# Iterated inverse of the landmark kernels: two products per combination joined in one of 128 columns, and the product with K formed once

## The chip, the cores and the metric

The kernel runs on one core of a Trainium2 chip. The metric is the device time of one execution in microseconds (us); the kernel before was run three times: 1388.27, 1389.30 and 1391.72 us, median 1389.3 us. All data is 32 bit floating point.

## The reference, cut to what matters

The program is a tower of layers (a tokenizer, a convolution and memory layer, a Nystrom attention, three expert layers, a test time training layer, a softmax attention). The change is inside the Nystrom attention of layer 1, where twelve heads of four images each need an inverse of a 64 by 64 matrix:

```python
def iterative_inv(K, n_iter=6):
    I = jnp.eye(K.shape[-1], dtype=K.dtype)
    denom = jnp.max(jnp.sum(K, axis=-2), axis=-1)[..., None, None]
    V = jnp.swapaxes(K, -1, -2) / denom
    for _ in range(n_iter):
        KV = K @ V
        V = 0.25 * V @ (13.0 * I - KV @ (15.0 * I - KV @ (7.0 * I - KV)))
    return V
...
SV = kernel1 @ iterative_inv(kernel2) @ (kernel3 @ V)
```

The start value is K transposed over a number, so A = K V starts as K times K transposed over that number, a symmetric matrix. Each new V is the old V times a polynomial in A, called R below, so each new A is the old A times that polynomial, and stays symmetric; R is symmetric too.

## The kernel before, in words

The program is a row of stages. Each stage is one block in which every engine has its own list of instructions, and all engines meet at its end. `nystrom_attention` (L1148) runs the stages of the attention; `nystrom_landmark_kernel` (L1222) leaves K transposed in `nys_KT` and the start values of V and V transposed in `nys_inv` and `nys_invT` (L1321 and L1322, both by DVE), `nystrom_invert` (L1475) does the six iterations, and `nystrom_apply` (L1557) uses only V transposed.

There are 48 matrices. Two of them share the 128 partitions (rows 0 to 63 and 64 to 127), which makes 24 combinations (`COMBOS`) of 64 columns each. A matmul of one matrix uses a 64 by 64 tile of TensorE, at position (0, 0) for the upper and (64, 64) for the lower one, in turn (L1518 to L1521). The 24 combinations form three groups of 8. A job is one product of one group: 16 matmuls, which fill one PSUM bank of 512 columns. In fp32 each matmul is two weight loads and two matmul records in the trace, so a job is 32 records. After a job one other engine takes the bank: ACT copies and scales (L1530), DVE subtracts from a multiple of the identity (L1541, called from L1548 for the first polynomial step and from L1553 for the others).

The order of the jobs is written out by hand (L1491 to L1494) and is the order of all engines: for each iteration A for groups 0, 1, 2; then C for the three groups; then E; then, group by group, V and VT. In the last iteration V is left out. A is K V, C and E are the two products with A in the polynomial, V is the new inverse and VT its transpose:

```python
products = {"A": (c.KT, c.V, "s"), "C": (A, R, "v"), "E": (A, R, "v"),
            "V": (c.VT, R, "s"), "VT": (R, c.VT, "s")}
```

The letter says who takes the product, "s" for ACT and "v" for DVE. An A job waits until ACT has taken V of the same group of the iteration before (L1507), a C job until DVE has formed 7I - A (L1509), an E job until DVE has taken C (L1511), V and VT until DVE has taken E (L1513). Banks are handed out in turn from eight (`Jobs.bank`), and a job waits until the job eight places before it has been taken (`bank_free`). ACT and DVE take jobs in the order of the list; on DVE the three steps 7I - A of an iteration stand ahead of the three C steps. No DMA is issued in the stage.

Of the kernel before, what the change touches and what calls it, by code (L numbers as in the profile page):

```python
# [24 lines left out]
P = 128  # L25
# [11 lines left out]
LM = 64  # L37
# [66 lines left out]
@contextmanager  # L104
def stage(nc, names):

    scope = ExitStack()
    made = {n: scope.enter_context(nc.semaphore(n + f"_{nc.get_next_instruction_name()}")) for n in names.split()}
    for sem in Used.sems:
        nc.gpsimd.sem_clear(sem)  # L110
    with nc.Block() as block:
        yield block, made
    if Used.scope is not None:
        Used.scope.close()
    Used.scope, Used.sems = scope, [made[n] for n in names.split()]
# [1024 lines left out]
COMBOS = B * PAIRS  # L1140
# [7 lines left out]
def nystrom_attention(c):  # L1148
    nc = c.nc
    with ExitStack() as mem:  # L1150
        def sb(name, shape):
            return mem.enter_context(nc.sbuf_tensor(name, shape, F32))
        c.Vtok = sb("nys_Vtok", [P, NT, D])
        c.k1T = sb("nys_k1T", [P, PAIRS, T])
        c.W = sb("nys_W", [P, COMBOS, HD])
        c.QL, c.KL = sb("nys_QL", [P, HG, B * LM]), sb("nys_KL", [P, HG, B * LM])
        with ExitStack() as early:
            c.QT, c.KTok = c.sb("nys_QT", [P, HG, T], early), c.sb("nys_KT_feat", [P, HG, T], early)
            nystrom_project(c)
            nystrom_token_kernels(c)  # L1160

        c.KT, c.V, c.VT = (sb(n, [P, COMBOS, LM]) for n in ("nys_KT", "nys_inv", "nys_invT"))
        nystrom_landmark_kernel(c)
        nystrom_invert(c)
        nystrom_apply(c)
# [309 lines left out]
def nystrom_invert(c):  # L1475

    nc = c.nc
    G, ITERS, BANKS = 3, 6, 8
    PER = COMBOS // G
    half_rows = [slice(0, LM), slice(LM, P)]  # L1480
    with ExitStack() as mem:
        def sb(name, shape):
            return mem.enter_context(nc.sbuf_tensor(name, shape, F32))
        A = sb("inv_A", [P, COMBOS, LM])
        R = sb("inv_rest", [P, COMBOS, LM])
        eyes = sb("inv_eyes", [P, 3, LM])

        products = {"A": (c.KT, c.V, "s"), "C": (A, R, "v"), "E": (A, R, "v"),
                    "V": (c.VT, R, "s"), "VT": (R, c.VT, "s")}
        order = []  # L1490
        for it in range(ITERS):  # L1491
            last_names = ("VT",) if it == ITERS - 1 else ("V", "VT")
            for names in (("A",), ("C",), ("E",), last_names):
                order += [((name, g, it), products[name][2]) for g in range(G) for name in names]  # L1494
        with stage(nc, JOB_SEMS + "eyes_ready rest_ready") as (block, s):
            jobs = Jobs(c, s, order, list(range(BANKS)))

            def group(m, g):
                return m[:, PER * g:PER * g + PER, :].rearrange("p c l -> p (c l)")

            @block.tensor
            def _(pe):
                for key, _ in order:
                    name, g, it = key
                    jobs.bank_free(pe, key)
                    if name == "A" and it:
                        pe.wait_ge(*jobs.taken(("V", g, it - 1)))  # L1507
                    if name == "C":
                        pe.wait_ge(s["rest_ready"], it * G + g + 1)  # L1509
                    if name == "E":  # L1510
                        pe.wait_ge(*jobs.taken(("C", g, it)))  # L1511
                    if name in ("V", "VT"):
                        pe.wait_ge(*jobs.taken(("E", g, it)))  # L1513
                        if it:
                            pe.wait_ge(*jobs.taken(("VT", g, it - 1)))
                    lhsT, rhs, _ = products[name]
                    bank = jobs.bank(key)
                    for i in range(PER):  # L1518
                        for half, r in enumerate(half_rows):
                            last = pe.matmul(bank[r, i * LM:(i + 1) * LM], lhsT[r, PER * g + i, :], rhs[r, PER * g + i, :],  # L1520
                                             start=True, stop=True, tile_position=(LM * half, LM * half))  # L1521
                    last.then_inc(s["product_ready"], 1)

            @block.scalar
            def _(act):
                for key in jobs.by("s"):
                    name, g, it = key
                    act.wait_ge(*jobs.ready(key))
                    dst, scale = {"A": (A, 1.0), "V": (c.V, 0.25), "VT": (c.VT, 0.25)}[name]
                    nc.scalar.mul(group(dst, g), jobs.bank(key), scale).then_inc(s["scalar_took"], 1)  # L1530

            @block.vector
            def _(dve):
                for i, a in enumerate((7.0, 15.0, 13.0)):
                    for half, r in enumerate(half_rows):
                        nc.vector.tensor_scalar(eyes[r, i, :], c.ident[r, r], a, None, ALU.mult).then_inc(s["eyes_ready"], 1)
                dve.wait_ge(s["eyes_ready"], 6)

                def minus(out, product, eye):

                    return nc.vector.scalar_tensor_tensor(out, product, -1.0, eyes[:, eye, :].unsqueeze(1).to_broadcast(  # L1541
                        [P, PER, LM]), ALU.mult, ALU.add)

                for it in range(ITERS):
                    for g in range(G):
                        z = slice(PER * g, PER * g + PER)
                        dve.wait_ge(*jobs.taken(("A", g, it)))
                        minus(R[:, z, :], A[:, z, :], 0).then_inc(s["rest_ready"], 1)  # L1548
                    for name in ("C", "E"):
                        for g in range(G):  # L1550
                            z = slice(PER * g, PER * g + PER)
                            dve.wait_ge(*jobs.ready((name, g, it)))
                            minus(R[:, z, :], jobs.bank((name, g, it)).rearrange("p (c l) -> p c l", c=PER),  # L1553
                                  {"C": 1, "E": 2}[name]).then_inc(s["vector_took"], 1)
# [1173 lines left out]
def first_layers(c):  # L2728
    gated_convolutions(c)
    entangled_ffn(c)  # L2730
    nystrom_attention(c)
# [236 lines left out]
```

## Time and profile before

| | before |
|---|---|
| runs, median (lowest to highest) | 1389.3 us (1388.27 to 1391.72) |
| the profiled execution, its own time | 1385.39 us |
| its span in the profile | 1383.6 us |
| PE (matmul) busy | 1047.0 us, 76% of the span, 8821 instructions |
| PEld (weight load) busy | 828.0 us, 60% |
| DVE busy | 573.9 us, 41% |
| ACT busy | 387.1 us, 28% |
| POOL busy | 221.7 us, 16% |
| mean granted TensorE clock | 0.830 of 2.4 GHz |

The profile is that of one execution. A busy share is the mean over many stages, so it doesn't say what one stage waits for; the rows further down do. In the trace a time in us is counted from the start of the span, PE is the matmul part of TensorE, PEld its weight loads, DVE the vector engine, ACT the scalar engine, POOL GpSimd. The trace's names for the tiles here: `nys_KT`, `nys_inv` (V), `nys_invT` (V transposed), `inv_A`, `inv_rest` (R), `inv_eyes` (the multiples of the identity). Where a matmul's two operands are given, their order is not that of the code.

### The profile page before, as it was taken

The numbers are of one execution on the slowest core, as the hardware profiler recorded it, in microseconds if no ns is written. First come the engines' busy times: TensorE is split into PE (matmuls) and PEld (weight loads), VectorE is DVE, ScalarE is ACT, GpSimd is POOL, SyncE is SP. The second block draws the span as 40 slices with busy tenths as digits, with TensorE's granted clock in tenths as the row PEclk, the third lists the DMA queues.
The fourth block names the chain that finished last, engine by engine and source line by source line (L and its number), as shares of the span: only waits on it lengthen the run. The fifth ranks groups of instructions, "written<-read, shape, count | busy, mean of one in ns | idle before, by whom it ended". The sixth has DMA issues, their size and how long they took to land. (4 is left out here: it accounts for less than half of the span.)

```text
span 1383.6 us, 22245 instructions
## 1 busy us (share of the span) xinstructions
PE 1047.0 (76%) x8821; PEld 828.0 (60%) x8821; DVE 573.9 (41%) x1399; ACT 387.1 (28%) x863; POOL 221.7 (16%) x216
## 2 busy tenths in 40 slices
PE   7887887807978558994399948945997889617994
PEld 7475575403645458984299925434996455516994
DVE  0674944574225865445122246241223355521222
ACT  0534533202324312321044321121221334502221
POOL 0101960111000000021422200002222000131221
PEclk9898898757995778996599969956999789757998
DMA  9400000210020000007654349305443720016443
GB/s 371 111 1 1 1 1 2 46 31 16 0 67 0 0 1 4 4 4 149 184 181 156 108 123 208 59 1 177 149 152 94 152 52 1 1 37 200 143 153 107
DMA packets 55638, 112.43 MB, mean 81 GB/s; under 512 B 6536, under 2 KB 36608, under 8 KB 55408
## 3 DMA queue, kind: packets, MB, share of 16 engines
q1 hardware_dynamic: 39456, 86.80, 22.7%
q0 software_dynamic: 5856, 13.20, 2.8%
q10 hardware_dynamic: 10224, 11.01, 2.6%
q8 instruction: 71, 1.16, 0.3%
q14 instruction: 31, 0.25, 0.1%
HBM read 91.08 MB, written 19.91 MB: 80 GB/s over the span
## 5 line engine op out<-in xcount | busy, mean ns | idle before, releaser
L1957 PE MATMUL psum<-moe_w,moe_hidden 128*128 128x192 f32 x552 | 99.5, 331 | 0.0
L251 PE MATMUL psum<-ident,normed 128*96 128x128 f32 (+1 forms) x168 | 36.6, 356 | 72.3 <-DVE normed L242 57.3
L1957 PEld LDWEIGHTS psum<-moe_w,moe_hidden 128*128 128x128 f32 x552 | 88.6, 190 | 2.9
L2033 DVE TENSOR_SCALAR moe_rows<-psum 128x192 f32<-128x192 f32 x46 | 16.5, 358 | 169.0 <-PE psum L1957 169.0
L1906 POOL DMA_INDIRECT returned_rows<-moe_rows,moe_goes_to x46 | 48.8, 1060 | 189.6 <-DVE moe_rows L2033 189.6
L1942 PE MATMUL psum<-moe_rowsT,moe_w 128*128 128x128 f32 x552 | 72.5, 283 | 8.5 <-ACT moe_rowsT L1982 8.3
L1942 PEld LDWEIGHTS psum<-moe_rowsT,moe_w 128*128 128x128 f32 x552 | 70.2, 199 | 9.8 <-ACT moe_rowsT L1982 8.7
L251 PEld LDWEIGHTS psum<-ident,normed 128*96 128x96 f32 (+1 forms) x168 | 22.6, 163 | 84.4 <-DVE normed L242 44.8
L2018 DVE COPY moe_w<-experts_w 128x1158 f32 (+1 forms) x46 | 35.0, 763 | 51.5 <-issue 29.2
L2004 ACT ACTIVATE moe_hidden<-psum,moe_w 128x128 f32<-128x128 f32 x138 | 38.1, 375 | 61.8 <-PE psum L1947 61.8
L1926 PE MATMUL psum<-ident,moe_rows 128*128 128x128 f32 x46 | 15.1, 327 | 48.2 <-DMA moe_rows<-block_rows 48.2
L1957 PE MATMUL psum<-switch_w,switch_hidden 128*128 128x192 f32 x276 | 49.7, 331 | 0.0
L1957 PEld LDWEIGHTS psum<-switch_w,switch_hidden 128*128 128x128 f32 x276 | 44.3, 190 | 1.4
L1947 PE MATMUL psum<-moe_rowsT,moe_w 64*128 64x128 f32 x552 | 44.6, 296 | 0.0
L2033 DVE TENSOR_SCALAR switch_rows<-psum 128x192 f32<-128x192 f32 x23 | 8.2, 358 | 82.2 <-PE psum L1957 82.2
L1999 ACT ACTIVATE switch_hidden<-psum 128x384 f32<-128x384 f32 x46 | 20.1, 488 | 79.5 <-PE psum L1947 79.5
L233 ACT ACTIVATE rstd<-mv,eps 128x2 f32<-128x2 f32 x56 | 16.2, 294 | 90.3 <-DVE mv L227 90.3
L1999 ACT ACTIVATE moe_hidden<-psum 128x384 f32<-128x384 f32 x46 | 20.1, 488 | 73.6 <-PE psum L1947 73.6
L1906 POOL DMA_INDIRECT returned_rows<-switch_rows,switch_goes_to x23 | 25.2, 1095 | 95.9 <-DVE switch_rows L2033 95.9
L2602 DVE TENSOR_REDUCE att_negmax<-psum 128x4 f32<-128x1024 f32 x24 | 29.2, 1224 | 24.2 <-PE psum L2544 16.4
L1947 PEld LDWEIGHTS psum<-moe_rowsT,moe_w 64*128 64x128 f32 x552 | 35.6, 193 | 5.7 <-issue 0.4
L370 PE MATMUL psum<-convw,patches 128*128 128x128 f32 x256 | 31.0, 287 | 9.7 <-DMA patches<-patches_dram 9.7
(463 smaller groups left out, 2349.0 us busy)
## 6 DMA issues: line engine op xcount, KB each, us to landing
moe_w<-moe_w_dram SPq DMA_DIRECT2D x46, 576.0 KB, 3.8
switch_w<-switch_w_dram SPq DMA_DIRECT2D x23, 576.0 KB, 3.8
block_rows<-zero_row SPq DMA_DIRECT2D x3, 2219.5 KB, 13.4
experts_w<-moe_w_dram SPq DMA_DIRECT2D x2, 2304.0 KB, 19.5
experts_w<-moe_w_dram SPq DMA_DIRECT2D x6, 768.0 KB, 23.6
experts_w<-switch_w_dram SPq DMA_DIRECT2D x1, 4608.0 KB, 35.5
experts_w<-switch_w_dram SPq DMA_DIRECT2D x3, 1536.0 KB, 39.0
patches<-patches_dram ACTq DMA_DIRECT2D x8, 512.0 KB, 11.9
```

The lines of the kernel that those rows point to most:

```text
L233: self.c.nc.scalar.activation(self.rstd[:, 0, z], self.mv[:, z, 1], ACT.Sqrt, bias=self.eps).then_inc(self.s["norm_std"], 1)
L251: last = pe.transpose(jobs.bank(key)[0:n, i * P:(i + 1) * P], self.XN[:, 2 * q + i, lo:lo + n], self.c.ident[:, :])
L370: last = pe.matmul(c.bank[t][:, 0:DT], patches[:, k, t * P:(t + 1) * P], convw[:, k, :], start=(k == 0), stop=(k == STEPS - 1))
L1906: nc.gpsimd.indirect_dma_start(c.returns, at, xs[:, b, 1:1 + D], None).then_inc(soft["returned"], 16)
L1942: pe.matmul(banks[half][:, i * P:(i + 1) * P], r1[u][:, m * P:(m + 1) * P], xT[:, b % RINGX, 0, :], start=(i == 0), stop=False, skip_group ...
L1947: last = pe.matmul(banks[half][:, i * P:(i + 1) * P], r1[u][r, FF + i * P:FF + (i + 1) * P], xT[r, b % RINGX, 1, :], start=False, stop=(i ...
L1957: last = pe.matmul(c.bank[2 * u][:, 0:D], hid[b % 2][:, m, :], r2[b % RING2][:, m, :], start=(m == 0), stop=(m == FT - 1))
L1999: last = nc.scalar.activation(hid[b % 2][:, 3 * half:3 * half + 3, :].rearrange("p m n -> p (m n)"), src[:, 0:HALF], func)
L2004: last = nc.scalar.activation(hid[b % 2][:, m, :], src[:, i * P:(i + 1) * P], func, bias=r1[u][:, FF + HALF + m:FF + HALF + m + 1])
L2018: nc.vector.tensor_copy(r1[b % RING][:, 0:width], c.wres[:, 0:E, 0:width][:, e, :]).then_inc(s["w1_copied"], 1)
L2033: nc.vector.tensor_scalar(xs[:, b, 1:1 + D], c.bank[2 * (b % RING)][:, 0:D], 1.0, None, ALU.mult).then_inc(s["outputs_taken"], 1)
L2602: nc.vector.tensor_reduce(dst, two_banks(("s", j)).rearrange("p x (i k) -> p x i k", i=TPB), AX.X, ALU.max, negate=True).then_inc(s["vecto ...
```

## The change

A and V transposed of a combination now stand side by side in one tile, `AV` of 2 times 64 columns per combination. The product with K (job A) is made in the first iteration alone. Jobs A (from the second iteration on), V and VT are replaced by `next`, which has R as its stationary operand and the 128 columns of A and V transposed as its moving one, and so gives the next A and the next V transposed at once. Both are scaled by 0.25. A `next` job is half a group, 4 combinations, or 8 matmuls of 128 columns, which again fill a bank. In the last iteration a job V of 64 columns forms V transposed. ACT takes A, `next` and V; DVE does what it did, with A read from the joint tile.

```diff
@@ nystrom_attention
-        c.KT, c.V, c.VT = (sb(n, [P, COMBOS, LM]) for n in ("nys_KT", "nys_inv", "nys_invT"))
+        c.KT, c.V = (sb(n, [P, COMBOS, LM]) for n in ("nys_KT", "nys_inv"))
+        c.AV = sb("nys_power_and_invT", [P, COMBOS, 2, LM])
+        c.VT = c.AV[:, :, 1, :]
@@ nystrom_invert
+    HALF = PER // 2
...
-        A = sb("inv_A", [P, COMBOS, LM])
         R = sb("inv_rest", [P, COMBOS, LM])
         eyes = sb("inv_eyes", [P, 3, LM])
-
-        products = {"A": (c.KT, c.V, "s"), "C": (A, R, "v"), "E": (A, R, "v"),
-                    "V": (c.VT, R, "s"), "VT": (R, c.VT, "s")}
-        order = []
+        A, AV = c.AV[:, :, 0, :], c.AV
+
+        order = [(("A", g, 0), "s") for g in range(G)]
         for it in range(ITERS):
-            last_names = ("VT",) if it == ITERS - 1 else ("V", "VT")
-            for names in (("A",), ("C",), ("E",), last_names):
-                order += [((name, g, it), products[name][2]) for g in range(G) for name in names]
+            for name in ("C", "E"):
+                order += [((name, g, it), "v") for g in range(G)]
+            if it < ITERS - 1:
+                order += [(("next", 2 * g + x, it), "s") for g in range(G) for x in range(2)]
+            else:
+                order += [(("V", g, it), "s") for g in range(G)]
...
                 for key, _ in order:
                     name, g, it = key
+                    bank = jobs.bank(key)
                     jobs.bank_free(pe, key)
-                    if name == "A" and it:
-                        pe.wait_ge(*jobs.taken(("V", g, it - 1)))
                     if name == "C":
                         pe.wait_ge(s["rest_ready"], it * G + g + 1)
                     if name == "E":
                         pe.wait_ge(*jobs.taken(("C", g, it)))
-                    if name in ("V", "VT"):
+                    if name == "next":
+                        pe.wait_ge(*jobs.taken(("E", g // 2, it)))
+                    if name == "V":
                         pe.wait_ge(*jobs.taken(("E", g, it)))
-                        if it:
-                            pe.wait_ge(*jobs.taken(("VT", g, it - 1)))
-                    lhsT, rhs, _ = products[name]
-                    bank = jobs.bank(key)
-                    for i in range(PER):
+                    for i, co in enumerate(combos_of(key)):
                         for half, r in enumerate(half_rows):
-                            last = pe.matmul(bank[r, i * LM:(i + 1) * LM], lhsT[r, PER * g + i, :], rhs[r, PER * g + i, :],
-                                             start=True, stop=True, tile_position=(LM * half, LM * half))
+                            at = (LM * half, LM * half)
+                            if name == "next":
+                                last = pe.matmul(bank[r, i * P:(i + 1) * P], R[r, co, :], AV[r, co, :, :].rearrange("p w l -> p (w l)"),
+                                                 start=True, stop=True, tile_position=at)
+                            else:
+                                lhsT, rhs = {"A": (c.KT, c.V), "C": (A, R), "E": (A, R), "V": (R, c.VT)}[name]
+                                last = pe.matmul(bank[r, i * LM:(i + 1) * LM], lhsT[r, co, :], rhs[r, co, :],
+                                                 start=True, stop=True, tile_position=at)
                     last.then_inc(s["product_ready"], 1)
...
-                    dst, scale = {"A": (A, 1.0), "V": (c.V, 0.25), "VT": (c.VT, 0.25)}[name]
-                    nc.scalar.mul(group(dst, g), jobs.bank(key), scale).then_inc(s["scalar_took"], 1)
+                    if name == "next":
+                        ins = nc.scalar.mul(AV[:, z, :, :].rearrange("p c w l -> p (c w l)"), jobs.bank(key), 0.25)
+                    else:
+                        out, scale = {"A": (A, 1.0), "V": (c.VT, 0.25)}[name]
+                        ins = nc.scalar.mul(out[:, z, :], jobs.bank(key).rearrange("p (c l) -> p c l", c=PER), scale)
+                    ins.then_inc(s["scalar_took"], 1)
...
-                        dve.wait_ge(*jobs.taken(("A", g, it)))
+                        dve.wait_ge(*jobs.taken(("next", 2 * g + 1, it - 1) if it else ("A", g, 0)))
                         minus(R[:, z, :], A[:, z, :], 0).then_inc(s["rest_ready"], 1)
```

## Rows read from the trace of the kernel before

**Rows 1.** The page: busy time of the engines; below, 40 slices of the span.

```profile
PE 1047.0 (76%) x8821; PEld 828.0 (60%) x8821; DVE 573.9 (41%) x1399; ACT 387.1 (28%) x863; POOL 221.7 (16%) x216
...
PE   7887887807978558994399948945997889617994
```

**Rows 2.** Stretches of the stage, one per iteration but for the first and last.

```profile
core 0: us, PE busy (x) PEld busy (x) DVE busy (x) ACT busy (x) POOL busy (x), PEclk, DMA share, GB/s
523.50:528.10 4.60, 4.08 (x77) 4.11 (x78) 1.83 (x7) 0.96 (x2) 0.00 (x0) 0.50 0.00 0
528.10:542.60 14.50, 14.50 (x503) 14.50 (x502) 6.09 (x10) 5.61 (x10) 0.00 (x0) 1.00 0.02 5
542.60:556.70 14.10, 14.10 (x488) 14.10 (x485) 6.11 (x9) 5.37 (x9) 0.00 (x0) 1.00 0.02 5
...
598.20:609.80 11.60, 10.66 (x358) 10.53 (x354) 6.08 (x9) 3.58 (x6) 0.00 (x0) 1.00 0.02 4
609.80:631.00 21.20, 15.88 (x192) 12.24 (x192) 11.61 (x38) 5.71 (x15) 7.58 (x3) 0.91 0.01 1
```

**Rows 3.** Waits, 523 to 612 us: engine, line, releaser: total us, times, longest.

```profile
DVE inv_rest L1541 <- ACT inv_A L1530: 38.8, 18, 7.0
ACT nys_inv L1530 <- PE psum L1520: 33.8, 15, 6.1
ACT inv_A L1530 <- PE psum L1520: 29.6, 18, 22.1
...
PEld psum L1520 <- issue: 5.0, 3, 4.3
PE psum L1520 <- PEq L111: 4.2, 1, 4.2
...
PE psum L1520 <- issue: 0.4, 2, 0.3
```

**Rows 4.** Timeline of PE, 523 to 541 us: start, us, what, records.

```profile
524.02 4.84 PE L1520 MATMUL psum<-nys_inv,nys_KT 64*64 64x64 f32 x96 [4.22 <-PEq L111]
528.68 5.78 PE L1520 MATMUL psum<-inv_rest,inv_A 64*64 64x64 f32 x192
534.28 1.11 PE L1520 MATMUL psum<-inv_rest,nys_invT 64*64 64x64 f32 x32
535.21 1.11 PE L1520 MATMUL psum<-nys_invT,inv_rest 64*64 64x64 f32 x32
536.15 1.11 PE L1520 MATMUL psum<-inv_rest,nys_invT 64*64 64x64 f32 x32
```

**Rows 5.** Timeline of PE, 700 to 704 us: an expert layer at full clock.

```profile
700.91 1.50 PE L1942 MATMUL psum<-moe_rowsT,moe_w 128*128 128x128 f32 x12
702.35 0.94 PE L1947 MATMUL psum<-moe_rowsT,moe_w 64*128 64x128 f32 x12
```

**Rows 6.** Timeline of PE, 1129 us: four row tiles, 256 columns.

```profile
1129.03 0.38 PE L2530 MATMUL psum<-att_KT,att_QT 32*128 32x256 f32 x2
1129.04 0.38 PE L2544 MATMUL psum<-att_QT,att_KT 32*128 32x256 f32 x2
1129.24 0.38 PE L2530 MATMUL psum<-att_KT,att_QT 32*128 32x256 f32 x2
```

**Rows 7.** Timeline, 541 to 545 us: a boundary between A and C.

```profile
542.60 0.69 DVE L1541 SCALAR_TENSOR_TENSOR inv_rest<-inv_A,inv_eyes 128x512 f32<-128x512 f32 x1 [0.24 <-ACT inv_A L1530]
542.68 5.80 PE L1520 MATMUL psum<-inv_rest,inv_A 64*64 64x64 f32 x192
542.90 0.60 ACT L1530 ACTIVATE inv_A<-psum 128x512 f32<-128x512 f32 x1 [0.34 <-PE psum L1520]
543.53 0.69 DVE L1541 SCALAR_TENSOR_TENSOR inv_rest<-inv_A,inv_eyes 128x512 f32<-128x512 f32 x1 [0.24 <-ACT inv_A L1530]
```

**Rows 8.** Timeline, 608 to 614 us: end of the stage and the next product.

```profile
608.90 0.60 ACT L1530 ACTIVATE nys_invT<-psum 128x512 f32<-128x512 f32 x1 [0.34 <-PE psum L1520]
...
609.80 2.98 PE L1585 MATMUL psum<-nys_W,nys_invT 64*64 64x16 f32 x96 [0.94 <-PEq L111]
```

More of the change, by code:

```diff
@@ L1483, in sb, with combos_of @@
             return mem.enter_context(nc.sbuf_tensor(name, shape, F32))
-        A = sb("inv_A", [P, COMBOS, LM])
         R = sb("inv_rest", [P, COMBOS, LM])
         eyes = sb("inv_eyes", [P, 3, LM])
-        products = {"A": (c.KT, c.V, "s"), "C": (A, R, "v"), "E": (A, R, "v"),
-                    "V": (c.VT, R, "s"), "VT": (R, c.VT, "s")}
-        order = []
+        A, AV = c.AV[:, :, 0, :], c.AV
+        order = [(("A", g, 0), "s") for g in range(G)]
         for it in range(ITERS):
-            last_names = ("VT",) if it == ITERS - 1 else ("V", "VT")
-            for names in (("A",), ("C",), ("E",), last_names):
-                order += [((name, g, it), products[name][2]) for g in range(G) for name in names]
+            for name in ("C", "E"):
[4 more added lines that the diff above has]
+                order += [(("V", g, it), "s") for g in range(G)]
         with stage(nc, JOB_SEMS + "eyes_ready rest_ready") as (block, s):
             jobs = Jobs(c, s, order, list(range(BANKS)))
-            def group(m, g):
-                return m[:, PER * g:PER * g + PER, :].rearrange("p c l -> p (c l)")
+            def combos_of(key):
+                name, g, _ = key
+                return range(HALF * g, HALF * g + HALF) if name == "next" else range(PER * g, PER * g + PER)
             @block.tensor
@@ L1526, in _ @@
                 for key in jobs.by("s"):
-                    name, g, it = key
+                    name, _, _ = key
+                    z = combos_of(key)
+                    z = slice(z.start, z.stop)
                     act.wait_ge(*jobs.ready(key))
-                    dst, scale = {"A": (A, 1.0), "V": (c.V, 0.25), "VT": (c.VT, 0.25)}[name]
-                    nc.scalar.mul(group(dst, g), jobs.bank(key), scale).then_inc(s["scalar_took"], 1)
+                    if name == "next":
[4 more added lines that the diff above has]
+                    ins.then_inc(s["scalar_took"], 1)
             @block.vector
```

## The prediction

> **What bounds the kernel now.** I read the page first. PE is busy for 76% of the span and no other engine for more than 41%, but the slices show that PE's share changes from stage to stage [rows 1], so the price of this change has to be read in its own stage. I then cut that stage, 523.5 to 609.8 us, into stretches of about one iteration. From 528.1 us on PE is busy for all of 14.50 and all of 14.10 us while DVE has 6.1 us of work and ACT 5.4 to 5.6 us; the granted clock is 1.00, which is 2.4 GHz; DMA moves next to nothing [rows 2]. The waits say the same: ACT and DVE wait for PE or for one another (38.8, 33.8 and 29.6 us), whereas PE waits only for the start of the stage (4.2 us) and for "issue", some tenths of a microsecond, never for ACT or DVE [rows 3]. So the stage is as long as PE's list of jobs: what leaves this list leaves the time, as long as the other two engines stay ahead.
>
> **The price of a job.** Jobs of 32 records with 64 columns start at 534.28, 535.21 and 536.15 us [rows 4], which is 0.933 us each, 29 ns a record. The first three, job A of the first iteration, ran at clock 0.50 (1.2 GHz) [rows 2]: from 524.02 to 528.68 us, 4.66 us [rows 4]. After them come 84 jobs: 18 C, 18 E, 15 A, 15 V, 18 VT. 84 x 0.933 = 78.4 us, and 528.68 + 78.4 = 607.1 us; the last eviction begins at 608.90 us, about 0.25 us after the end of its job [rows 8], so some 1.6 us of the stage are pauses of PE. I leave these, and the first three jobs, as they are.
>
> **Removed.** From the second iteration on job A goes: 5 x 3 = 15 jobs, 15 x 0.933 = 14.0 us. V and VT of the first five iterations go: 30 jobs, 28.0 us. Together 42.0 us of PE, and none of it lies beside other PE work. The 18 C, 18 E and the three last jobs stay at 64 columns and 0.933 us.
>
> **Added.** 30 `next` jobs of 8 matmuls, in all 15 groups x 32 records of 128 columns on 64 by 64 tiles. The trace has no such record, so I bound it. *Upper bound:* no overlap of the two tiles. 12 records of 128 columns over the full array take 1.50 us from the first start to the last end; less the 0.28 us of a record by itself, over 11 steps, that is 0.111 us a record [rows 5]. 32 x 0.111 = 3.55 us a group. *Lower bound:* 29 ns a record, whatever the columns, as a product of 16 columns shows: 96 records in 2.98 us, less the 0.2 us of one, is 29 ns each, as at 64 columns [rows 8]; 0.93 us a group. *What I take:* the two tiles overlap, and each takes as long as 128 columns take. On four row tiles, four records of 256 columns start every 0.21 us (1129.03, 1129.24) [rows 6], so a record's columns cost 0.21 / 256 = 0.82 ns each, about 0.107 us for 128, with the tiles side by side. The nearest row by shape are the records of 64 rows and 128 columns on two row tiles: 12 in 0.94 us, less 0.28, over 11 steps is 60 ns a record [rows 5], with a change of tile shape at its start in it, which this stage hasn't. Two records per 0.111 us make 16 x 0.111 = 1.78 us a group, 26.7 us for the 15.
>
> **Other engines.** ACT took 51 evictions and will take 3 + 30 + 3 = 36, each of 512 columns at 0.60 us [rows 7]: 9 us less, worth nothing, since ACT waits for PE [rows 3]. DVE keeps its 54 steps of 0.69 us [rows 7]; 18 of them read A, and the last jobs and L1322 write V transposed, with a stride of 128 instead of 64. I cost that at nothing: runs of 64 elements stay whole, and DVE's 6.1 us stand beside 10.9 us of PE in the new iteration (6 x 0.933 + 3 x 1.78). L1322, just ahead of the stage, isn't hidden; some tenths of a microsecond either way cover it.
>
> **The waits.** Job A's wait for V is gone. The new one is that C waits for 7I - A, which now waits for `next` through ACT. The same chain stands between A and C today. There the last A job ends about when C of group 0 starts (542.68 us); ACT starts at 542.90, DVE at 543.53, and it ends at 544.22, that is 1.54 us after [rows 7]. The C jobs of groups 0 and 1 cover 2 x 0.933 = 1.87 us. With 128 columns the last record takes some 0.05 us more to drain, which makes 1.6 us; it still fits, by about 0.2 us. Groups 0 and 1 have the later `next` jobs as cover, 3.6 and 1.8 us. Queued behind DVE's last 7I - A is the step on C of group 0; its E isn't due until 2.8 us after that start, and DVE is done with both at 2.3 us. Bank reuse goes back eight of 12 jobs, to products long taken. So PE stays the bound.
>
> **Sum.** 42.0 - 26.7 = 15.3 us less. Against the profiled execution, 1385.39 - 15.3 = 1370.1 us (span 1368.3). The median of the runs is 3.9 us above that execution; the compared time will be a median too, so 1389.3 - 15.3 = 1374.0 us. Later stages move forward whole: between 609.8 and 631 us DMA is idle [rows 2], so no transfer with a time of its own waits there. The granted clock may fall and rise at other places in them; PE's dips in the slices [rows 1] are many, and I allow 4 us either way.
>
> **Rivals.**
>
> *Weight loads set the pace.* The records of 16 columns, which cost the same 29 ns as those of 64 [rows 8], speak for a pace that isn't set by the moving columns. `next` halves the loads per moving column. If 128 columns went at 29 ns too, a group would cost 0.93 us, 12.8 us less in all: 1361 us. Against it is the 0.82 ns a column [rows 6], which leaves no room for 128 columns in less than 0.107 us on one tile. 5%. The Trainium skill (TensorE: Matmul & The Clock Gate, LDWEIGHTS) puts a load at its columns over 1.2 GHz, an estimate of 53 ns for 64 columns, or 27 ns a record with two tiles side by side; by that alone this rival's time would come out. That both limits lie at 29 ns at 64 columns agrees with the trace, and so the rule decides nothing at 128.
>
> *The evictions become the bound.* If the chain PE, ACT, DVE, PE isn't covered at the new boundary, PE stands still once an iteration. The margin is only 0.2 us; should C of group 2 and what follows wait for the whole 1.6 us each time, 5 x 1.6 = 8 us come back: 1382 us. For it: ACT and DVE stand in series there. Against it: today's boundary has the same chain and no wait of PE on it [rows 3, 7]. 9%. The Trainium skill (TensorEngine Tiling (Array Packing), PSUM Bottleneck) warns that tiling speeds up TensorE but not the evacuation of PSUM, which may become the bottleneck; in this trace it isn't, with 6.1 us of DVE in 14.1.
>
> *The two tiles don't overlap with 128 columns.* Then a group costs 3.55 us against the 2.80 us of the A, V and VT jobs that it replaces: 15 x 0.75 = 11.3 us more, 1400.6 us, slower. It decides from 2.80 / 32 = 87 ns a record on: above this the change loses. For it there is only that no record of this form is in the trace. Against it are the row tiles at 128 and 256 columns [rows 5, 6], and the diagonal tiles at 64 (29 ns a record is half of what 64 columns cost at 0.82 ns). 3%.
>
> *The joint product is no joint product.* Were each matmul of 128 columns issued as two of 64, 64 records would cost 1.87 us a group, and the time would be 1375.3 us, which can't be told from the forecast by time, only by the count of records. 2%.
>
> **How the numbers follow.** The forecast itself has 81%. About 0.3% (4.2 us) is what a measurement of this kernel can tell from no change, so the time would have to stay above 1385.1 us not to count as faster: half of what lies above the eviction rival's 1382 us, and mishaps of the clock, 4%; slower 3%; faster 93%. The range takes the forecast with 4 us on each side for the clock, one more below for pauses of PE that go with fewer instructions and some 2 below towards the first rival, three above towards the evictions: 1367 to 1381 us.
>
> **What would show it.** In the stage: 1152 + 96 + 96 records of 64 columns and 480 of 128; `next` jobs of 16 records starting every 0.89 us; C and E every 0.933 us; iterations of 10.9 us; the stage 70 to 71.5 us from 523.5 us, with the next product (L1585) starting near 594.5 us. A gap of PE ahead of C of group 2, released by DVE, would show the second rival. A `next` job of 0.47 us would show the first, of 1.78 us the third. A clock of 0.50 inside the stage after its first 5 us, or a later stage that is longer by more than 4 us, would make the prediction wrong though the sum held.

## The result, and the profile after

| | before | changed |
|---|---|---|
| runs, median (lowest to highest) | 1388.78 us (1383.39 to 1391.72), 4 runs | 1371.1 us (1370.42 to 1373.16), 4 runs |
| the profiled execution, its own time | 1385.39 us | 1370.42 us |
| its span | 1383.6 us | 1368.7 us |
| instructions | 22245 | 20295 |
| the stage: first record of job A to the first of the product with W | 85.78 us | 68.36 us |

The kernel is faster by 1.3%, ratio 0.9872 with the 95% interval 0.985 to 0.9894. The forecast was 1374.0 us, range 1367 to 1381. The page of the changed kernel has 15.5 us less of PE than the first row of [rows 1], in 960 matmul records less, while DVE stays where it was:

```profile
PE 1031.5 (75%) x7861; PEld 812.4 (59%) x7861; DVE 574.0 (42%) x1399; ACT 378.4 (28%) x848; POOL 221.7 (16%) x216
```

The stretches of the stage, in the columns of [rows 2]:

```profile
522.50:527.10 4.60, 3.98 (x75) 4.01 (x76) 1.91 (x8) 0.86 (x2) 0.00 (x0) 0.50 0.00 0
527.10:538.50 11.40, 11.40 (x313) 11.40 (x312) 6.77 (x10) 3.87 (x7) 0.00 (x0) 1.00 0.02 4
538.50:549.40 10.90, 10.90 (x294) 10.90 (x292) 6.08 (x9) 3.63 (x7) 0.00 (x0) 1.00 0.02 4
...
592.00:614.00 22.00, 16.77 (x184) 12.96 (x180) 11.61 (x38) 6.36 (x15) 7.52 (x3) 0.81 0.01 2
```

An iteration is 10.84 us (538.61 - 527.77 in the rows below) instead of some 14.1, PE is busy for all of it, DVE's 6.1 us are unchanged. PE is still the bound. The timeline of PE, in the columns of [rows 4], with the product behind the stage that answers to the last of [rows 8]:

```profile
527.77 5.78 PE L1529 MATMUL psum<-inv_rest,nys_power_and_invT 64*64 64x64 f32 x192
533.37 5.42 PE L1525 MATMUL psum<-nys_power_and_invT,inv_rest 64*64 64x128 f32 x96
538.61 5.77 PE L1529 MATMUL psum<-inv_rest,nys_power_and_invT 64*64 64x64 f32 x192
...
591.49 2.98 PE L1600 MATMUL psum<-nys_W,nys_power_and_invT 64*64 64x16 f32 x96 [0.94 <-PEq L111]
```

Six `next` jobs (L1525) take 538.61 - 533.37 = 5.24 us, 0.873 us each and 54.6 ns a record; six C and E jobs (L1529) take 533.37 - 527.77 = 5.60 us, 0.933 us each, as before. The way from `next` over ACT and DVE at the boundary at 538.61 us, which answers to [rows 7]:

```profile
538.82 0.60 ACT L1541 ACTIVATE nys_power_and_invT<-psum 128x512 f32<-128x512 f32 x1 [0.28 <-PE psum L1525]
539.45 0.69 DVE L1556 SCALAR_TENSOR_TENSOR inv_rest<-nys_power_and_invT,inv_eyes 128x512 f32<-128x512 f32 x1 [1.06 <-ACT nys_power_and_invT L1541]
```

7I - A of the last group is ready at 539.45 + 0.69 = 540.14 us, 1.53 us after the start of the C jobs; C of the last group is due 1.87 us after that start. Last, the waits of PE in the stage have only the two at its start; the pauses for "issue" inside it, which [rows 3] had besides, are gone:

```profile
PEld psum L1529 <- issue: 4.3, 1, 4.3
PE psum L1529 <- PEq L111: 4.2, 1, 4.2
```

So the stage gave 17.4 us, 2.1 us more than the sum of 15.3. The two executions are only 14.97 us apart: the changed one was 0.9 us ahead where the stage begins, on code that is the same, and lost 3.4 us behind the stage.

### The profile page after: what moved, and what is told of

Same layout as the page of the kernel before. It is cut to its first block and busy times, and to the rows that moved or that the text cites. A ratio compares the mean times of both kernels' runs of the same rounds, so it can differ in the third digit from the quotient of the medians.

```text
span 1368.7 us, 20295 instructions
## 1 busy us (share of the span) xinstructions
PE 1031.5 (75%) x7861; PEld 812.4 (59%) x7861; DVE 574.0 (42%) x1399; ACT 378.4 (28%) x848; POOL 221.7 (16%) x216
## 5 line engine op out<-in xcount | busy, mean ns | idle before, releaser
L2033 DVE COPY moe_w<-experts_w 128x1158 f32 (+1 forms) x46 | 35.0, 763 | 51.5 <-issue 29.2
L2617 DVE TENSOR_REDUCE att_negmax<-psum 128x4 f32<-128x1024 f32 x24 | 29.2, 1223 | 24.4 <-PE psum L2559 16.4
```

Of the source, the lines that this page charges most:

```text
L2033: nc.vector.tensor_copy(r1[b % RING][:, 0:width], c.wres[:, 0:E, 0:width][:, e, :]).then_inc(s["w1_copied"], 1)
L2617: nc.vector.tensor_reduce(dst, two_banks(("s", j)).rearrange("p x (i k) -> p x i k", i=TPB), AX.X, ALU.max, negate=True).then_inc(s["vecto ...
```

## The experiments

Stage is the length defined in the table above. "Pauses" are the gaps of more than 0.12 us between the starts of neighbouring records of PE after job A, as the trace has them. Two executions whose clock rises at different moments of job A differ by 0.4 us in the stage (the first two profiles of the changed kernel: 4.0 and 3.1 us after its start, job A 4.65 and 4.22 us long), so each stage is set against the profile with the same moment. The two profiles of before differ by 0.9 us, of which 0.5 us lies in gaps between records and not in the clock.

| run | edit | stage, us | against | pauses, us | time, us |
|---|---|---|---|---|---|
| before, first profile | | 85.78 | | 1.07 | 1385.39 |
| before again | none | 84.88 | | 1.10 | 1390.65 |
| changed, first profile | | 68.36 | 85.78 | 0 | 1370.42 |
| changed again | none | 67.95 | 84.88 | 0 | median 1369.58 |
| two of 64 | joint product in two | 71.99 | 68.36 | 1.60 | median 1372.34 |
| halves apart | order inside a job | 72.52 | 67.95 | 0 | 1376.10 |
| 7I - A twice | DVE work added | 71.09 | 68.36 | 2.77 | 1370.72 |
| V jobs back | PE jobs added | 82.36 | 68.36 | 0 | 1381.41 |
| factors on W | 80 columns, not 128 | 57.98 | 67.95 | 0 | median 1363.96 |
| all upper first | order over six jobs | 91.51 | 67.95 | 0 | 1404.78 |
| two of 64, V back | 2784 records of 64 | 84.98 | 84.88 | 0.98 | 1390.05 |
| four tiles | each `next` twice | 71.11 | 68.36 | 2.58 | 1375.03 |
| factors on W again | | 59.05 | 68.36 | 0.55 | median 1364.10 |
| changed, third profile | | 67.94 | | 0 | median 1375.37 |

### Both kernels again

> The kernel before, unchanged, for a second profile. The profile of the change showed its stage 17.4 us shorter where the prediction's sum had 15.3; 1.3 us of that are four pauses of PE of 0.2 to 0.5 us that only the profile of before had. If the pauses belong to the longer list of PE instructions, this profile has pauses of 1 us or more in all in the stage again, at the same places in the list, and the stage is 85.8 us long (first record of job A to the first of the product with W). If they are chance, it has fewer and the stage is 84.4 to 84.8 us. Behind the stage, starts may differ from the first profile by up to 4 us, where the granted clock falls at other places.

> The changed kernel, unchanged. The stage is 68.4 us again within 0.1 us if nothing in it is chance. Time 1371 us, ratio 0.987. My theory for the 2.5 us that the profile of the change lost again behind the stage is the granted clock (3.4 us more at half clock by the end): then this profile loses another amount, between 0 and 4 us, and the amount goes with the time at half clock. The rival, something in the change that slows later stages, would show the same loss in the same stages.

The changed kernel against before, both in runs on one chip: 0.9842, interval 0.9812 to 0.9871. With the clock's rise at the same moment, the stage gives 85.78 - 68.36 = 17.4 us and 84.88 - 67.95 = 16.9 us. Of the two stages expected to come back, 85.8 and 68.4 us, neither did: 84.88 us has fewer small gaps and the earlier rise of the clock, 67.95 us the earlier rise alone. The pauses of before came back with nearly the same total, 1.10 us: 33, 41 and 52 us behind the first C record in the first profile (three of them, 1.07 us, not the four with 1.3 us of the expectation), 33, 40, 48 and 52 us in the second, with other lengths. Behind the stage the second profile of the changed kernel lost nothing, it gained: from the router's product to the end it took 750.1 us, 752.6 us in both profiles of before, 755.2 us in the first of the changed kernel and 755.6 us in its third (last experiment). The time at half clock in that part goes along: 252 us, 264 and 261 us, 271 and 271 us. From the product with W to the router's product it took 21.2 us where the first took 22.0 us, with a clock of 0.90 where the first had 0.81 (the last row of the stretches above):

```profile
595.60:617.00 21.40, 15.99 (x193) 12.40 (x194) 11.61 (x38) 5.99 (x15) 7.57 (x3) 0.90 0.01 2
```

So no fixed loss comes with the change; the clock goes along with it, and I did not take the stages apart. What the clock does to one same stretch is plain well ahead of the change, in the projection of the attention and the layer before it, in two profiles whose code is the same there: from the start of that layer's last product to the start of the projection's last product it is 44.4 us in the third profile of the changed kernel, at a mean clock of 0.92, and 41.1 us in the second profile of the kernel with the factors on W, at 1.00. So a single pair of profiles tells a gain in one stage to a tenth, and the whole time only to a few microseconds.

### Where the price of a record comes from

```diff
-   pe.matmul(bank[r, i*P:(i+1)*P], R[r, co, :], AV[r, co, :, :].rearrange("p w l -> p (w l)"), ...)
+   for w in range(2):   # outside the loop over the halves
+       pe.matmul(bank[r, i*P+w*LM : i*P+(w+1)*LM], R[r, co, :], AV[r, co, w, :], ...)
```

> The joint product issued as two matmuls of 64 columns each, with everything else as changed. My theory (a record lasts as long as its columns, and the joint product is worth little over two separate ones with the same operand): next goes from 1.745 us to 2 x 0.933 = 1.87 us a group, 15 x 0.12 = 1.8 us more, stage 70.2 us, time 1373 us. The rival (the halved number of weight loads is what pays): clearly more than 1.8 us, up to the 12.8 us of a product at 29 ns a record. If the pauses go with the number of instructions, some tenths of a microsecond come on top.

Against the first profile of the changed kernel the stage is 3.6 us longer, 71.99 us where 70.2 us and some tenths were expected: 1.8 us are the price of the jobs, as expected (15 x 0.12), 1.8 us are gaps, 1.6 us of them in four pauses. ACT's evictions show the pace, 0.93 us a half group against 0.873 us:

```profile
534.78 0.60 ACT L1542 ACTIVATE nys_power_and_invT<-psum 128x512 f32<-128x512 f32 x1 [5.94 <-PE psum L1526]
535.71 0.60 ACT L1542 ACTIVATE nys_power_and_invT<-psum 128x512 f32<-128x512 f32 x1 [0.34 <-PE psum L1526]
```

Joining the two products is worth 1.8 us as such, and the pauses with it. The other 14.0 us of 42.0 - 26.2 = 15.8 us are the 15 V jobs, which nothing needs any more. The reverse test puts them back:

```diff
+               order += [(("oldV", g, it), "s") for g in range(G)]      # ahead of next
+   "oldV": (c.VT, R)        # PE;  ACT: c.V, scale 0.25
```

> The changed kernel with the 15 V jobs put back ahead of next, evicted by ACT into the old tile, which nothing reads. If a job of PE costs its 0.933 us wherever it stands: 14.0 us more, stage 82.4 us, time about 1385 us. If the pauses of PE go with the number of instructions, up to 1 us more. If the new order hides work that the old one did not: less than 13 us.

The stage grew by 82.36 - 68.36 = 14.00 us, which is 15 x 0.933. The time of this one run was 1381.4 us, lower than the 1385 us expected; one execution doesn't tell 4 us.

```diff
    # next: A and W side by side, tile [P, COMBOS, 80]; last job R x W, 16 columns
-   pe.matmul(bank[r, i*P:(i+1)*P], R[r, co, :], AV[r, co, :, :].rearrange("p w l -> p (w l)"), ...)
+   pe.matmul(bank[r, i*80:(i+1)*80], R[r, co, :], AW[r, co, :], ...)
    # nystrom_apply, unchanged in its code: lhsT = c.VT, now the start value; rhs = c.W, now with all factors
```

> A further step: R and A commute, so the six factors R can be applied to W (16 columns per matrix, which the next stage multiplies with the inverse) in place of V transposed; the next stage multiplies the result with the start value of V. next streams A and W, 80 columns instead of 128, the last job 16 instead of 64. My theory (time by columns once they are above 64): a pair of records 70 to 72 ns instead of 109, a group 1.12 to 1.15 us instead of 1.745, 15 x 0.6 = 9 us less, stage 59.2 to 59.5 us, time 1362 us, ratio to before 0.981. The rival (weight loads or the issue of records have a floor above 71 ns a pair with loads between them, or the shorter next uncovers the evictions): less than 7 us saved, with pauses of PE ahead of C.

The stage is 57.98 us, 10.0 us less than the 67.95 us beside it where 9 us were expected: 9.5 us are the `next` jobs, 0.3 us the shorter way from the last record, now of 16 columns, to the product with W (0.83 us, before 1.16 us). The median time, 1364.0 us, is 2 us above the expected one. PE starts the six `next` jobs of an iteration at 538.52 us and the following C at 541.85 us:

```profile
538.52 3.50 PE L1524 MATMUL psum<-nys_power_and_W,inv_rest 64*64 64x80 f32 x96
541.85 5.77 PE L1531 MATMUL psum<-inv_rest,nys_power_and_W 64*64 64x64 f32 x192
```

That is 3.33 us for 96 records, 34.7 ns each, and ACT takes the six results in 3.20 us. With 54.6 ns at 128 columns, a record costs (54.6 - 34.7) / 48 = 0.41 ns a column with two tiles at work, so 0.83 ns a column on one, the 0.82 ns that the prediction took from [rows 6]. At 64 columns this line would give 28.1 ns; the measured 29.2 ns are the floor that the 16 columns of [rows 8] also show. What sets that floor, the weight loads or something else that each record needs, was not tried. The ratio to before is 0.9813, interval 0.9793 to 0.9832; the changed kernel's on the same chip, 0.9842 (0.9812 to 0.9871), just overlaps it, so it is the stage that shows the gain here.

### How the two tiles run side by side

```diff
-   for i, co in enumerate(combos_of(key)):
-       for half, r in enumerate(half_rows):
+   cells = [(i, co, half) for i, co in enumerate(combos_of(key)) for half in range(2)]
+   if name == "next":
+       cells.sort(key=lambda x: x[2])      # all of the upper rows, then all of the lower
+   for i, co, half in cells:
```

> The eight matmuls of a next job in another order: all of the upper 64 rows, then all of the lower. My theory: the two tiles only run side by side when neighbours in the list use different tiles, so a record takes 0.107 to 0.111 us instead of 0.0545, a group 3.4 to 3.6 us, 15 x 1.7 to 1.8 = 25 to 27 us more: stage 94 to 95 us, time 1396 to 1398 us, slower than before the change. The rival (the order of the list does not matter, since the queue finds the idle tile): no change, 1371 us.

A miss: 72.52 - 67.95 = 4.6 us more where 25 were expected. ACT's evictions come every 0.985 us instead of every 0.873 us:

```profile
542.47 0.60 ACT L1544 ACTIVATE nys_power_and_invT<-psum 128x512 f32<-128x512 f32 x1 [0.39 <-PE psum L1528]
543.45 0.60 ACT L1544 ACTIVATE nys_power_and_invT<-psum 128x512 f32<-128x512 f32 x1 [0.39 <-PE psum L1528]
```

and at the end of the six `next` jobs a C record (L1532) starts while records of `next` (L1528), which stand ahead of it in the list, are still to start:

```profile
543.81 0.27 PE L1532 MATMUL psum<-inv_rest,nys_power_and_invT 64*64 64x64 f32 x1
543.92 0.27 PE L1528 MATMUL psum<-nys_power_and_invT,inv_rest 64*64 64x128 f32 x1
543.92 0.22 PE L1532 MATMUL psum<-inv_rest,nys_power_and_invT 64*64 64x64 f32 x1
544.02 0.27 PE L1528 MATMUL psum<-nys_power_and_invT,inv_rest 64*64 64x128 f32 x1
```

So TensorE takes a later matmul for an idle tile ahead of earlier ones for a busy tile. The next run asks how far it looks.

```diff
+   def nexts(it, half):       # all six jobs with half 0, then all six with half 1
+       for g in range(2 * G): ...
+           for i, co in enumerate(combos_of(key)): last = pe.matmul(... half ...)
+           if half == 1: last.then_inc(s["product_ready"], 1)
```

> The six next jobs of an iteration with all 24 matmuls of the upper rows first (96 instructions with their weight loads), then all 24 of the lower. The run with halves apart inside a job lost only 4.2 us where 25 were expected, and its records of the two tiles start in a mixed order, so TensorE looks past waiting instructions for the idle tile. My theory now: it does so over a limited number of instructions, at least the 16 of that run and fewer than 96. Then part of the overlap is lost here: the stage grows by 5 to 20 us (full loss: 48 records of 0.109 us alone, 5.2 us an iteration, 26 us in all). The rival (no limit that matters): less than 2 us more. The other rival (the earlier result came from something else, the list is kept in order): 26 us more, time 1396 us.

23.6 us more, above my 5 to 20 and near the full loss of 26 us. The starts of the 96 records of an iteration are 109 ns apart but for the last four of the upper and the first four of the lower rows, which go in pairs; the last four of the lower rows then go in pairs with the first C records. That is also what is left against the rival of a list kept in order. So it looks about four matmul records ahead, no further. The run with halves apart agrees: its job of 16 records takes nine steps of 109 ns (0.985 us) where eight would do, four pairs of upper and lower records, four pairs of lower records and upper ones of the next job, and one record alone. The price of the prediction's third rival is thereby measured: 109 ns a record (predicted 111) for lone tiles. And the neighbours in the list do matter, once more than a few of one tile stand together.

```diff
+   q = half_rows[1 - half]
+   pe.matmul(c.bank[7][q, i*P:(i+1)*P], R[r, co, :], AV[r, co, :, :].rearrange("p w l -> p (w l)"),
+             start=True, stop=True, tile_position=(LM * half, LM * (1 - half)))
    last = pe.matmul(bank[r, i*P:(i+1)*P], ...)      # unchanged; BANKS = 7
```

> Every matmul of next is made twice, the second time on the tile beside (same rows of the array, the other columns) into a bank that nothing reads; seven banks go round for the rest. It asks whether the idle half of the array is free. If four 64 by 64 tiles run side by side: four records in 0.109 us, only the issue shows, 0 to 3 us more. If the two tiles that share their rows share the stream: next doubles, 15 x 1.745 = 26 us more, stage 94 us.

The doubled work cost 2.75 us, and 2.6 us are pauses. ACT's evictions in an iteration without a pause come 0.87 us apart, as fast as with two tiles:

```profile
546.45 0.60 ACT L1544 ACTIVATE nys_power_and_invT<-psum 128x512 f32<-128x512 f32 x1 [5.88 <-PE psum L1528]
547.32 0.60 ACT L1544 ACTIVATE nys_power_and_invT<-psum 128x512 f32<-128x512 f32 x1 [0.28 <-PE psum L1528]
```

Four tiles of 64 by 64 run side by side, four records in 109 ns; half of the array is idle in the stage of the changed kernel. The Trainium skill (TensorEngine Tiling (Array Packing), Key Properties) says that different tiles can load weights and multiply in parallel; this run agrees.

### The evictions

```diff
+   minus(spare_R[:, z, :], A[:, z, :], 0)
    minus(R[:, z, :], A[:, z, :], 0).then_inc(s["rest_ready"], 1)
```

> DVE forms each 7I - A twice, first into a spare tile: 18 steps of 0.69 us more, 12.4 us of DVE work. My theory (PE bounds the stage, and the C jobs of groups 0 and 1 cover the way from next through ACT and DVE with 0.3 us to spare): only what goes over the cover shows, 0.69 - 0.3 = 0.4 us for each of six iterations, 2 to 3 us in all, stage 70.4 to 71.4 us, with a pause of PE ahead of C of group 2. The rival (evictions are the bound): the whole 12.4 us, stage 80.8 us.

2.7 us more for 12.4 us of added work. At each of the five boundaries behind `next` PE pauses once, for 0.46 us from start to start, and DVE is the one it waits for (in the first iteration it pauses twice, 0.45 us together):

```profile
540.77 0.68 DVE L1557 SCALAR_TENSOR_TENSOR inv_rest<-nys_power_and_invT,inv_eyes 128x512 f32<-128x512 f32 x1
541.60 2.10 PE L1530 MATMUL psum<-inv_rest,nys_power_and_invT 64*64 64x64 f32 x65 [0.25 <-DVE inv_rest L1557]
```

The spare can be read from this. A second step right behind another starts 0.61 us later (540.16 and 540.77 us), and 0.43 us of it show in PE's list (0.46 less the usual 0.03 us), so the spare is 0.2 us and not the 0.3 us expected. The difference is the way from DVE to PE: DVE ends at 541.45 us, PE starts 0.15 us later, and 1.87 - 1.53 - 0.15 us is 0.2 us again. The evictions are no bound. Here the time (1370.7 us) doesn't show what the stage does.

### The pauses

```diff
    # the two edits "two of 64" and "V jobs back" together
```

> The joint product as two matmuls of 64 columns and the V jobs put back: the 2784 records of the kernel before, all of 64 columns, in the new order. The pauses of PE so far: about 1.1 us in both profiles of before, 1.6 us with two of 64, none in both profiles of the change and none with the V jobs back beside 128 columns. My theory: they come where 64 column records run on without a break, at 256 instructions in 3.7 us, which the supply of instructions only just keeps up with (one block of 16 KB each 3.7 us in that trace). Then there are pauses here again, 1 to 2.5 us, and the stage is 85 to 86.5 us. The rival (chance): no pauses, 84.3 us.

The pauses came back, 0.98 us in all, as expected or just below, and the stage is as long as that of before (84.98 and 84.88 us). The instruction queue of the DMA view carries 16 KB a packet; in before one packet comes for each 250 instructions of TensorE, loads counted (5497 and 22), so I take a packet for 256. In the first profiles of before (528 to 609 us) and of the changed kernel (528 to 591 us):

```profile
q8 instruction: 22, 0.36, 1.8%
```

```profile
q8 instruction: 13, 0.21, 1.4%
```

That is a packet each 3.7 and 4.8 us. V jobs back has 17 in 77 us, one each 4.5 us; two of 64 has 17 in 67 us, four tiles 17 in 66 us, this run 21 in 79 us, before again 22 in 80 us. All five profiles with a packet each 3.7 to 4.0 us have pauses of 1.0 to 2.6 us; the three of the changed kernel, V jobs back, halves apart and all upper first, with 4.5 us or more, have none; the kernel with the factors on W stands between (4.0 and 4.2 us) and has 0 and 0.55 us. The number of records alone doesn't decide: 2304 in V jobs back without pauses, 2304 in two of 64 with them. Two marks in the traces point at the packets. Counted from TensorE's first instruction in the trace, all 14 pauses of the four profiles with 64 column records alone (before twice, two of 64, two of 64 with V back) begin behind an instruction whose number is a multiple of 256 and 192 or 193 more. And PE goes on 1.26 to 1.67 us after a packet has landed, in these 14 and in the 15 gaps over 0.12 us of four tiles and of the factors on W again, while the packet before it had landed 3.5 to 4.5 us earlier. That PE waits there for the supply of instructions is what both marks say; no run changed the supply itself.

### The further step again

> The factors applied to W again, beside the changed kernel on the same chip. Its stage was 58.0 us, 10.0 us shorter than that of the change, but its time only some 6 us lower than the change's; its profile had 10.2 us at half clock behind the stage where the second profile of the change had 3.4 us. If this belongs to where the clock's steps happen to fall, this profile may have 3.4 us there and a stage with what follows (to the router's product) that is 3 us shorter; if the shorter stage brings it about, it is there again. Stage 58.0 us. Time 1362 to 1364 us.

> The changed kernel once more on that chip, for the distance between the two: 6 to 9 us slower than the kernel with the factors on W, time 1369 to 1372 us, stage 68 to 68.4 us.

With the factors on W, 0.9817 (0.9784 to 0.9849), stage 59.05 us where 58.0 us were expected: 0.4 us are the later rise of the clock, the rest gaps that the first profile didn't have. The changed kernel on that chip, 0.9878 (0.9849 to 0.9907), 1375.4 us and so higher than expected. The further step is 11.3 us faster there, more than the 6 to 9 us expected, and 5.6 us faster by the earlier medians on the other chip; its stage is 9.3 to 10.0 us shorter. Behind the stage it loses 3.2 us again, in both profiles (24.4 us where the second and third of the changed kernel have 21.2 us), with a clock of 0.71 where the changed kernel had 0.90 in its second profile:

```profile
586.70:611.00 24.30, 19.16 (x192) 15.09 (x192) 11.61 (x38) 5.70 (x15) 7.55 (x3) 0.71 0.01 2
```

In both the clock falls to half between the last record of the stage and the product with W, 57.7 and 58.6 us into the stage, and stays there for 10.2 us; in the second profile of the changed kernel it fell 3.4 us behind the start of the product with W and stayed for 3.4 us. Ahead of the fall stood the last jobs, of 16 columns. But such jobs are not needed for it: with four tiles, whose last jobs have 64 columns, the clock also fell for 10.2 us, 1.3 us behind the start of the product with W, and that stretch took 24.8 us; with halves apart it fell for 6.8 us, 2.3 us behind it. What brings the longer fall about was not tried.

## Why the prediction was right

**What bounds the kernel.** Right. PE's list is the stage: V jobs put back cost 14.00 us, 12.4 us of DVE work cost 2.7 us.

**Removed.** Right to the tenth: 45 jobs at 0.933 us, 42.0 us. That none of it lay beside other work is shown for the 15 V jobs, which cost 14.00 us when put back.

**Added.** Taken 26.7 us, measured 30 x 0.873 = 26.2 us. The price of 0.111 us for a pair came from a block of the expert layer [rows 5]; the column price of [rows 6] by itself, 0.107 us, lay on the other side of the measured 0.109 us. The choice between the ends 3.55 and 0.93 us by columns and side by side tiles was right, and both ends are explained now: 109 ns a record is what tiles cost without overlap, and 29 ns is a floor that lies below the price of 128 columns.

**The pauses.** The step that failed: "I leave these, and the first three jobs, as they are". The pauses, 1.1 us in gaps over 0.12 us and up to 0.5 us in smaller ones, went with the change, in all three of its profiles. The sum put this at nothing; only the range had 1 us for it. They belong to stretches in which PE goes through 256 instructions in about 4 us or less. 15.3 + 0.5 + 1.1 = 16.9 us, with 0.5 us from the price of `next`, is the second pair of stages; the first pair has 0.5 us more in the small gaps of before.

**The waits.** Right, with a size off: 1.53 us instead of 1.6 us, since ACT starts 0.21 us behind the next job whatever the columns. The spare of about 0.2 us is what the run with 7I - A twice gives, but partly by luck: the way was taken 0.07 us too long, and the 0.15 us from DVE's end to PE's start were left out.

**Other engines.** The wider stride costs DVE nothing: 0.69 us a step as before.

**The later stages.** "Move forward whole", with 4 us either way for the clock, held: the first pair of profiles gained 17.4 us in the stage and 15.0 us in all, the second profile lost nothing behind it. The medians fell by 17.7 us, in the second series of runs by 21.4, in the third by 15.6, while the stage gave 17.4 and 16.9 us in the two pairs of profiles. So the sum is borne out by the stage; that the medians moved by nearly the same amount is partly luck.

**The rivals.** Weight loads as pace: at 80 columns and more the columns set it (34.7 and 54.6 ns); at 64 and fewer there is a floor that doesn't go by the columns, and whether it is the loads stays open. Evictions: no, by 0.2 us. No overlap: no; it would have cost what was said. Two of 64: it was told apart by the records, 480 of 64x128.

## What to carry to other kernels

Read the bound of the stage that is changed, then price each job by its record and its columns; where PE's list is the stage, ask which product falls away if another one is had in a new way. Here 14.0 of the 15.8 us came from V, which was needed only to form the next A; joining two products with the same stationary operand gave 1.8 us and the pauses. Ask which operand has to be wide at all: since the factors commute, 16 columns of the vector they are meant for do what 64 columns of the inverse did, for another 10 us of the stage. Matmuls on the tile of one position shouldn't stand together in the list in more than a few. And read a spare to the start of the engine that waits, not to the end of the one before it.

## What the runs showed of the hardware that I had not expected

- With the factors on W the clock fell 3.7 us earlier against the product with W than in the second profile of the changed kernel, and stayed at half for 10.2 us instead of 3.4 us, in both profiles: 3.2 of the 10 us gained were lost again at once. Four tiles had a fall of 10.2 us there too.
